# Gated cross-attention block: attention two groups ahead, narrow TensorE tiles for scores and values

## The chip, the cores and the metric

The kernel runs on one core of one Trainium2 chip. The metric is the device time of the launch in microseconds (us); lower is better.

## The reference

For x of shape (4, 1024, 256) and a context of shape (4, 64, 256) the reference computes, in float32:

```
q = layernorm(x) @ Wq + bq                       # 16 heads of 16
k, v = ctx @ Wk + bk, ctx @ Wv + bv              # 64 keys per batch
w = softmax(where(mask == 0, -1e9, q.k / 4))     # over the 64 keys
x = x + tanh(g_xattn) * ((w.v) @ Wo + bo)
h = gelu(layernorm(x) @ w1[e].T + b1[e])         # expert e = token // 128, hidden 1024
x = x + tanh(g_ffn) * (h @ w2[e].T + b2[e])
```

Expert e owns the 128 tokens e*128 to e*128+127 of each of the 4 batches.

## The kernel before

The work is cut into E = 8 groups, one for each expert. A group is 4 tiles (one per batch) of 128 tokens, 512 tokens in all, and every group goes through attention and then through the feed-forward part (FFN). There is no planner: each engine has its own list of steps, written out by hand, and the engines wait for one another's semaphores. A loop runs over the groups; its `iteration(e, g, more)` does the FFN of group e between the pieces of the attention of g = e + 1, and prepares `x_transposed` and `queries` of g + 1. What stands ahead of the loop does attention of group 0 and `queries(1)`. After the loop the FFN of the last group stands alone.

Large products are made from three float32r products of a high and a low part (`passes`, L398 to L408, which `queries`, `out_projection`, `hidden` and `ffn_out` call): ACT makes the high part from PSUM and DVE the low part, by subtraction. In detail, for one group:

- `scores(g, t)` (L474 to L489): for each tile t eight products with 256 moving columns. The stationary operand is `qT`, 128 rows (64 rows of q's high part, 64 of its low part) by 128 tokens; the moving operand is `keys_hi` and then `keys_lo`, in which each head's 16 rows are kept and the others are zero, so that a full 128-row product gives four heads of 64 keys.
- `maxima` and `shift` on DVE (L868, L877) read the two score banks, `exps` on ACT (L697) works in place in `prob`, which has two buffers for the four tiles.
- `prob_transposed` (L498): eight 128x128 transposes per tile into `trans_ps`, which `prob_out` (L704) copies out.
- `weighted_values(g, t)` (L502 to L509): for each tile eight plain float32 products with `probT` stationary (128 columns) and `vals` moving, 96 columns of which 34 count: 32 values of a pair of heads and the two denominators. `normalise` on DVE takes the reciprocal of the 16 denominators (L887) and multiplies (L889).
- `o_transposed` (L455): eight transposes of `attn`, then `o_hi` and `o_lo`, then `out_projection` and `residual`.
- Layer norms: statistics on DVE, the power -1/2 on POOL (`power`, L281), and `scaled` on DVE (L841).
- FFN: `hidden` fills the two banks `hid_ps` in turn, ACT's `gelu` (L721) writes the SBUF tile `hid`, `h_hi` (L729) and `h_lo` (L906) split it; `ffn_out` (96 products of 256 columns) accumulates in the same two banks, `final` adds to x. POOL splits the weights of the next expert (L298, L302) as SP brings them in, and adds the biases to x.

What sets the order on TensorE around the change is this list:

```
for f in range(3): hidden(e, f)
scores(g, 0)
for f in range(3, 5): hidden(e, f)
scores(g, 1)
for f in range(5, FC): hidden(e, f)
scores(g, 2)
...
```

## Time and profile before

| | |
|---|---|
| median of 3 runs | 408.03 us (407.17 to 410.51) |
| profiled execution: its span, from the first to the last instruction | 409.2 us |
| busy TensorE / VectorE / ScalarE / GpSimd | 390.9 / 314.4 / 228.6 / 221.7 us |
| the same as a share of the span | 96% / 77% / 56% / 54% |
| DMA, mean over the span | 68 GB/s |

The trace gives the span of its execution and no time around it. A share of busy time is an average over stages; TensorE's busy time is modelled from the starts of its instructions, so for its cost the distance from one start to the next is read. PE is TensorE's matmuls and PEld its weight loads, DVE is VectorE, ACT ScalarE, POOL GpSimd, SP the engine that issues the transfers.

### The profile page before, as it was taken

The numbers are of one execution on the slowest core, as the hardware profiler recorded it, in microseconds if no ns is written. First come the engines' busy times: TensorE is split into PE (matmuls) and PEld (weight loads), VectorE is DVE, ScalarE is ACT, GpSimd is POOL, SyncE is SP. The second block draws the span as 40 slices with busy tenths as digits, with TensorE's granted clock in tenths as the row PEclk, the third lists the DMA queues.
The fourth block names the chain that finished last, engine by engine and source line by source line (L and its number), as shares of the span: only waits on it lengthen the run. The fifth ranks groups of instructions, "written<-read, shape, count | busy, mean of one in ns | idle before, by whom it ended". The sixth has DMA issues, their size and how long they took to land.

```text
span 409.2 us, 7979 instructions
## 1 busy us (share of the span) xinstructions
PE 390.9 (96%) x2716; PEld 355.6 (87%) x2716; DVE 314.4 (77%) x632; ACT 228.6 (56%) x342; POOL 221.7 (54%) x273
## 2 busy tenths in 40 slices
PE   4989879999999999999999999999999999998997
PEld 4778758999889988999889988999889998898887
DVE  3999878597887789687986789687896789745461
ACT  1587266833876357833777346843767346841560
POOL 4679286055940869045950859035950859430740
PEclk9999979999999999999999999999999999999899
DMA  5940202102130021302130021302120021330101
GB/s 172 332 183 13 92 1 66 50 2 104 51 115 0 6 96 51 115 0 103 51 115 0 0 103 51 115 0 103 51 103 13 0 103 51 117 104 1 51 2 51
DMA packets 7742, 28.02 MB, mean 68 GB/s; under 512 B 1648, under 2 KB 3056, under 8 KB 5680
## 3 DMA queue, kind: packets, MB, share of 16 engines
q1 hardware_dynamic: 7728, 27.84, 18.9%
q8 instruction: 8, 0.13, 0.1%
q14 instruction: 6, 0.05, 0.0%
HBM read 23.65 MB, written 4.19 MB: 68 GB/s over the span
## 4 chain that ended last, share of the span: by engine, by line
issue 44%; POOL 26%; PE 19%; DVE 6%; POOLq 1%; DMA 1%; ACT 1%; SPq 1%; DVEq 0%
POOL w_lo L302 13%; POOL xs L290 4%; PE hid_ps L400 3%; PE hid_ps L405 3%; PE hid_ps L408 3%; PE attn_ps L507 3%; POOL rstd L281 3%; POOL xs L326 3%; POOL w_hi L298 3%; PE trans_ps L498 2%; PE score_ps L408 1%; DVE norm L841 1%; DMA xs<-in_x 1%; PE score_ps L400 1%; PE score_ps L405 1%
## 5 line engine op out<-in xcount | busy, mean ns | idle before, releaser
L281 POOL TENSOR_TENSOR rstd<-var_eps,minus_half 128x2 f32<-128x2 f32 x32 | 23.3, 745 | 154.3 <-DVE var_eps L832 154.2
L302 POOL TENSOR_TENSOR w_lo<-w_raw,w_hi 128x512 fp32r<-128x512 f32 x64 | 88.4, 1410 | 0.0
L906 DVE TENSOR_TENSOR hT_lo<-hid,hT_hi 128x512 fp32r<-128x512 f32 x64 | 61.1, 977 | 15.5 <-ACT hT_hi L729 15.3
L400 PE MATMUL hid_ps<-w_hi,hT_hi 128*128 128x256 f32 x240 | 71.3, 297 | 0.0
L408 PE MATMUL hid_ps<-w_hi,hT_lo 128*128 128x256 f32 x240 | 68.4, 285 | 0.0
L405 PE MATMUL hid_ps<-w_lo,hT_hi 128*128 128x256 f32 x240 | 68.3, 285 | 0.0
L721 ACT ACTIVATE hid<-hid_ps,b_sb 128x512 f32<-128x512 f32 x64 | 44.1, 689 | 34.4 <-DVE hT_lo L906 18.3
L507 PE MATMUL attn_ps<-vals,probT 128*128 128x96 f32 x512 | 60.4, 274 | 0.0
L507 PEld LDWEIGHTS attn_ps<-vals,probT 128*128 128x128 f32 x512 | 59.1, 192 | 0.0
L400 PE MATMUL hid_ps<-fT_hi,w_hi 128*128 128x512 f32 x128 | 52.8, 413 | 0.9 <-ACT fT_hi L715 0.7
L704 ACT ACTIVATE probT<-trans_ps 128x512 f32<-128x512 f32 x64 | 34.8, 595 | 28.3 <-PE trans_ps L498 27.7
L298 POOL TENSOR_SCALAR w_hi<-w_raw 128x512 fp32r<-128x512 f32 x64 | 45.0, 730 | 6.7 <-DMA w_raw<-in_w 5.2
L400 PEld LDWEIGHTS hid_ps<-w_hi,hT_hi 128*128 128x128 f32 x240 | 46.5, 194 | 0.3
L405 PEld LDWEIGHTS hid_ps<-w_lo,hT_hi 128*128 128x128 f32 x240 | 46.5, 194 | 0.2
L408 PEld LDWEIGHTS hid_ps<-w_hi,hT_lo 128*128 128x128 f32 x240 | 46.3, 193 | 0.0
L405 PE MATMUL hid_ps<-fT_lo,w_hi 128*128 128x512 f32 x112 | 44.5, 398 | 0.0
L408 PE MATMUL hid_ps<-fT_hi,w_lo 128*128 128x512 f32 x112 | 44.2, 395 | 0.0
L692 ACT ACTIVATE qT<-score_ps,bq_sb 64x512 fp32r<-64x512 f32 x32 | 21.9, 683 | 37.3 <-PE score_ps L404 30.4
L729 ACT ACTIVATE hT_hi<-hid 128x512 fp32r<-128x512 f32 x64 | 40.5, 632 | 2.0
L868 DVE TENSOR_REDUCE smax<-score_ps 128x8 f32<-128x512 f32 x60 | 38.5, 682 | 0.4
L877 DVE TENSOR_TENSOR prob<-score_ps,smax 128x512 f32<-128x512 f32 x60 | 38.4, 680 | 0.0
L841 DVE TENSOR_SCALAR norm<-xs,stat,rstd 128x256 f32 (+1 forms) x64 | 35.6, 604 | 1.6 <-POOL rstd L281 0.9
(128 smaller groups left out, 823.9 us busy)
## 6 DMA issues: line engine op xcount, KB each, us to landing
w_raw<-in_w SPq DMA_DIRECT2D x16, 1024.0 KB, 4.8
out<-xs SPq DMA_DIRECT2D x7, 512.0 KB, 2.6
xs<-in_x SPq DMA_DIRECT2D x1, 3072.0 KB, 15.3
xs<-in_x SPq DMA_DIRECT2D x2, 512.0 KB, 5.2
b_sb<-in_b SPq DMA_DIRECT2D x8, 128.0 KB, 4.7
out<-xs SPq DMA_DIRECT2D x1, 384.0 KB, 2.3
probT<-in_ctx SPq DMA_DIRECT2D x1, 256.0 KB, 3.8
prob<-in_wk SPq DMA_DIRECT2D x1, 256.0 KB, 4.4
```

What stands on the lines that cost most here:

```text
L298: gp.tensor_scalar(hi[:, part], w_raw[:, part], 1.0, 0.0, ALU.mult, ALU.add).then_inc(hi_parts, 1)
L302: last = gp.tensor_tensor(lo[:, part], w_raw[:, part], hi[:, part].bitcast(F32), ALU.subtract)
L400: mm(o, w_hi, m_hi, start=start, stop=False)
L405: mm(o, w_hi, m_lo, start=False, stop=False)
L408: return mm(o, w_lo, m_hi, start=False, stop=stop)
L507: last = mm(attn_ps[t % 2][:, j * PW:j * PW + PVN], probT[:, t % 2, j, :], vals[:, t, j * PW:j * PW + PVN], start=True, stop=True)
L721: activation(hid[:, f % 2, :], hid_ps[f % 2][:, :], ACT.Gelu, bias=b1_bias(e, f)).then_inc(gelu_done, 1)
L729: activation(hT_hi[:, f, :], hid[:, f % 2, :], ACT.Copy).then_inc(h_hi_ready, 1)
L841: v.tensor_scalar(norm[:, t, :], xg[:, t, :], stat2[:, n, t, 0:1], rstd[:, n, t:t + 1], ALU.subtract, ALU.mult).then_inc((xn_ready, x1n_re ...
L868: v.tensor_reduce(smax[:, t % 2, c * HG:(c + 1) * HG], bank[c][:, :].rearrange("p (h k) -> p h k", k=K), AX_X, ALU.max).then_inc(max_done, 1)
L877: v.tensor_tensor(prob[:, t % 2, c * TOK:(c + 1) * TOK].rearrange("p (h k) -> p h k", k=K), bank[c][:, :].rearrange("p (h k) -> p h k", k= ...
L906: v.tensor_tensor(hT_lo[:, f, :], hid[:, f % 2, :], hT_hi[:, f, :].bitcast(F32), ALU.subtract).then_inc(h_ready, 1)
```

## The change

- The loop runs one group deeper: `iteration(e, a, g, n, core, more)` does the FFN of e, the output projection, residual and second layer norm of a = e + 1, scores to values of g = e + 2, and layer norm and queries of n = e + 3. What stands ahead of the loop does attention of groups 0 and 1 and the queries of group 2; the last FFN but one runs with no attention beside it but `out_projection` and `f_transposed` of the last group.
- Scores are eight plain float32 products per tile with 32 rows and 128 moving columns, on four row tiles of the array that write to four banks (`score_ps` and `trans_ps`). `q_out` copies q once (128x512); `q_hi`, `q_lo`, the high and low keys and what made them are gone.
- Values are 16 plain float32 products per tile, with `vals` or `counted` stationary (32 columns) and `probT` moving (128 columns), on four column tiles. They come out transposed, with the denominators repeated for each of the 32 rows, so that `o_transposed` is gone and the reciprocal covers 256 elements where it covered 16.
- `prob` has four buffers. `gelu` works in place in PSUM over the four banks `hid_ps` and `attn_ps`; `hid` is gone. `h_lo` reads PSUM.
- `scaled` moves from DVE to ACT, as x * rstd + bias, and POOL computes that bias in four more small operations per layer norm.
- The load of x's first group is issued from ACT's queue where it was the fifth transfer that SP issued.

The core of the diff:

```diff
-qT = sb("qT", [P, C * 2, TOK], F32R)
-oT_hi, oT_lo = qT[:, 0:C, :], qT[:, C:2 * C, :]
-prob = sb("prob", [P, 2, H * K])
+qT = sb("qT", [P, C, TOK])
+oT_hi = sb("oT_hi", [P, C, TOK], F32R)
+oT_lo = sb("oT_lo", [P, C, TOK], F32R)
+prob = sb("prob", [P, B, H * K])
...
-keys_hi = sb("keys_hi", [P, B, C, HG, K], F32R)
-keys_lo = sb("keys_lo", [P, B, C, HG, K], F32R)
-vals = sb("vals", [P, B, (PAIRS - 1) * PW + PVN])
+keys = sb("keys", [P, B, C, 2, K])
+vals = sb("vals", [P, B, PAIRS, PW])
+counted = sb("counted", [P, PW])
...
+score_two = stack.enter_context(nc.psum_tensor("score_ps", [P, 2, TOK], F32))
+trans_two = stack.enter_context(nc.psum_tensor("trans_ps", [P, 2, TOK], F32))
+hid_two = stack.enter_context(nc.psum_tensor("hid_ps", [P, 2, TOK], F32))
+attn_two = stack.enter_context(nc.psum_tensor("attn_ps", [P, 2, TOK], F32))
+score_ps, trans_ps, hid_ps, attn_ps = ([two[:, i, :] for i in range(2)] for two in (score_two, trans_two, hid_two, attn_two))
+score_banks, spare_banks, side_banks = (score_two, trans_two), (hid_two, attn_two), (score_two, hid_two)
+h_banks = hid_ps + attn_ps
...
+def keys_part(side):
+    return (keys[:, :, :, side, :], kT.rearrange("p c b k -> p b c k"), parity[:, side:side + 1])
+def place(pair):
+    return pair % JJ * C + pair // JJ
...
+        for half in range(2):
+            tiles = slice(half * 2, half * 2 + 2)
+            pool.wait_ge((rstd1_ready, rstd2_ready)[n], g * 2 + half + 1)
+            gp.tensor_tensor(mean_rstd[:, n, tiles], stat2[:, n, tiles, 0], rstd[:, n, tiles],
+                             ALU.mult).then_inc((product1_ready, product2_ready)[n], 1)
+        for half in range(2):
+            tiles = slice(half * 2, half * 2 + 2)
+            pool.wait_ge((product1_ready, product2_ready)[n], g * 2 + half + 1)
+            gp.tensor_tensor(bias_ln[:, n, tiles], zeros[:, tiles], mean_rstd[:, n, tiles],
+                             ALU.subtract).then_inc((bias1_ready, bias2_ready)[n], 1)
...
+    def iteration(e, a, n, core, more):
         split_w2(e)
+        if not core:
+            power(a, 1)
+        pool.wait_ge(h_ps_ready, e * FC + FC)
+        split_w1(a)
         if more:
-            power(g + 1, 0)
-        pool.wait_ge(h_ps_ready, e * FC + FC)
-        split_w1(g)
-        power(g, 1)
+            power(n, 0)
+        if core:
+            power(a, 1)
         if more:
-            add_bo(g + 1)
-        add_b2(g)
-    with pool.Fori(0, E - 2) as i:
-        iteration(i, i + 1, True)
-    iteration(E - 2, E - 1, False)
+            add_bo(n)
+        add_b2(a)
...
-    def scores(g, t, bank=score_ps, before=1):
+    def scores(g, t, banks=score_banks, before=1):
+        if t >= before:
+            pe.wait_ge(shifted, g * (B * C) + (t - before) * C + C)
+        if t == 0:
+            pe.wait_ge(q_ready, g * C + C)
         for c in range(C):
-            if t >= before:
-                pe.wait_ge(shifted, g * (B * C) + (t - before) * C + c + 1)
-            if t == 0:
-                pe.wait_ge(q_ready, g * (C * 2) + c * 2 + 2)
-            for side in range(2):
-                heads = slice(side * HG // 2, (side + 1) * HG // 2)
-                o = bank[c][:, side * TOK // 2:(side + 1) * TOK // 2]
-                q = qT[:, c * 2 + side, t * P:(t + 1) * P]
-                mm(o, q, keys_hi[:, t, c, heads, :].rearrange("p h k -> p (h k)"), start=True, stop=False)
-                last = mm(o, q, keys_lo[:, t, c, heads, :].rearrange("p h k -> p (h k)"), start=False, stop=True)
-            last.then_inc(s_ps_ready, 1)
-    def prob_transposed(g, t):
+            for jj in range(JJ):
+                rows = slice(jj * 2 * HD, (jj + 1) * 2 * HD)
+                last = mm(banks[jj // 2][:, jj % 2, c * P:(c + 1) * P], qT[rows, c, t * P:(t + 1) * P],
+                          keys[rows, t, c, :, :].rearrange("p a k -> p (a k)"), start=True, stop=True)
+        last.then_inc(s_ps_ready, 1)
...
-    def weighted_values(g, t):
+    def weighted_values(g, t, first=False):
         pe.wait_ge(pT_ready, g * (B * C) + t * C + C)
-        if t >= 2:
+        if not first or t >= 2:
             pe.wait_ge(o_ready, g * B + t - 1)
-        for j in range(PAIRS):
-            last = mm(attn_ps[t % 2][:, j * PW:j * PW + PVN], probT[:, t % 2, j, :], vals[:, t, j * PW:j * PW + PVN],
-                      start=True, stop=True)
+        bank = attn_ps[t % 2]
+        for c in range(C):
+            for weights, at in ((None, 0), (counted[:, :], D)):
+                for j in range(QUADS):
+                    pair = c * QUADS + j
+                    lhs = vals[:, t, pair, :] if weights is None else weights
+                    last = mm(bank[j * PW:(j + 1) * PW, at + c * P:at + (c + 1) * P], lhs, probT[:, t % 2, place(pair), :],
+                              start=True, stop=True)
         last.then_inc(pv_ready, 1)
-    def o_transposed(g):
-        transposes(trans_ps, attn, o_ready, g * B, oT_ps_ready)
-    def out_projection(g):
...
-        if f >= 2:
-            pe.wait_ge(gelu_done, e * FC + f - 1)
+        if f == 2:
+            pe.wait_ge(o_ready, E * B if isinstance(e, int) and e > E - 3 else (e + 2) * B)
+        if f >= 4:
+            pe.wait_ge(h_ready, e * FC + f - 3)
...
-                pe.wait_ge(gelu_done, e * FC + FC - 1 + t)
+                pe.wait_ge(h_ready, e * FC + 5 + t)
...
+    def iteration(e, a, g, n, core, more):
+        hidden(e, 0)
+        hidden(e, 1)
+        if core:
+            scores(g, 0)
+        for f in range(2, 5):
             hidden(e, f)
+        if core:
+            scores(g, 1)
         for f in range(5, FC):
             hidden(e, f)
+        if core:
+            scores(g, 2)
+            ffn_out(e, 0, 0, FC)
+            scores(g, 3)
+            ffn_out(e, 1, 0, FC)
+            prob_transposed(g, 0)
+            out_projection(a)
+            prob_transposed(g, 1)
+            weighted_values(g, 0)
+            ffn_out(e, 2, 0, 2)
+            prob_transposed(g, 2)
+            weighted_values(g, 1)
+            ffn_out(e, 2, 2, 4)
+            if more:
+                pe.wait_ge(x1_ready, a * C + C)
+                x_transposed(n)
+            prob_transposed(g, 3)
+            weighted_values(g, 2)
+            if more:
+                queries(n)
+            ffn_out(e, 2, 4, FC)
+            weighted_values(g, 3)
+            pe.wait_ge(pT_ready, g * (B * C) + B * C)
+            f_transposed(a)
+            ffn_out(e, 3, 0, FC)
+        else:
+            out_projection(a)
+            for t in range(B - 1):
+                ffn_out(e, t, 0, FC)
+            f_transposed(a)
+            ffn_out(e, B - 1, 0, FC)
+    with pe.Fori(0, E - 3) as i:
+        iteration(i, i + 1, i + 2, i + 3, True, True)
+    iteration(E - 3, E - 2, E - 1, E, True, False)
+    iteration(E - 2, E - 1, E, E, False, False)
...
+    act.dma_start(xs[:, 0:B * D], x[0, :, :]).then_inc(x0_loaded, 16)
...
-    def q_hi(g):
+            activation(xT_hi[:, c, :], banks[c], ACT.Copy).then_inc(xT_hi_ready, 1)
+    def q_out(g):
         for c in range(C):
             act.wait_ge(q_ps_ready, g * C + c + 1)
-            for side in range(2):
-                rows = half_rows(side)
-                activation(qT[rows, c * 2 + side, :], score_ps[c][rows, :], ACT.Identity,
-                           bias=bq_sb[rows, c:c + 1]).then_inc(q_hi_ready, 1)
+            activation(qT[:, c, :], score_ps[c][:, :], ACT.Identity, bias=bq_sb[:, c:c + 1]).then_inc(q_ready, 1)
     def exps(g, t):
         act.wait_ge(shifted, g * (B * C) + t * C + C)
-        activation(prob[:, t % 2, :], prob[:, t % 2, :], ACT.Exp).then_inc(p_ready, 1)
+        activation(prob[:, t, :], prob[:, t, :], ACT.Exp).then_inc(p_ready, 1)
...
-    def o_hi(g):
-        for c in range(C):
-            act.wait_ge(oT_ps_ready, g * C + c + 1)
-            activation(oT_hi[:, c, :], trans_ps[c][:, :], ACT.Copy).then_inc(oT_hi_ready, 1)
+    def o_hi(g, half):
+        act.wait_ge(o_ready, g * B + half * 2 + 2)
+        part = slice(half * D, half * D + D)
+        activation(oT_hi[:, :, part], oT[:, :, part], ACT.Copy).then_inc(oT_hi_ready, 1)
...
+    def scaled(g, n):
+        xg = group(g)
+        norm = (norm_x, norm_f)[n]
+        for t in range(B):
+            if t % 2 == 0:
+                act.wait_ge((bias1_ready, bias2_ready)[n], g * 2 + t // 2 + 1)
+            activation(norm[:, t, :], xg[:, t, :], ACT.Identity, scale=rstd[:, n, t:t + 1],
+                       bias=bias_ln[:, n, t:t + 1]).then_inc((xn_ready, x1n_ready)[n], 1)
     def gelu(e, f):
         act.wait_ge(h_ps_ready, e * FC + f + 1)
-        if f >= 2:
-            act.wait_ge(h_ready, e * FC + f - 1)
-        activation(hid[:, f % 2, :], hid_ps[f % 2][:, :], ACT.Gelu,
+        activation(h_banks[f % 4], h_banks[f % 4], ACT.Gelu,
...
+    def iteration(e, a, g, n, core, more):
         nc.scalar.preload_act_table(ACT.Gelu)
         for f in range(FC):
             gelu(e, f)
             h_hi(e, f)
+        if core:
+            nc.scalar.preload_act_table(ACT.Exp)
+            for t in range(B):
+                exps(g, t)
+            prob_out(g, 0)
+            prob_out(g, 1)
+            if more:
+                scaled(n, 0)
+            prob_out(g, 2)
+            if more:
+                x_hi(n)
+            prob_out(g, 3)
+            if more:
+                q_out(n)
+            scaled(a, 1)
+            o_hi(g, 0)
+            f_hi(a)
+            o_hi(g, 1)
...
+        if t == 0:
+            dve.wait_ge(oT_ready, g * 2)
         if t >= 2:
             dve.wait_ge(o_ready, g * B + t - 1)
         dve.wait_ge(pv_ready, g * B + t + 1)
-        pairs = attn_ps[t % 2][:, 0:PAIRS * PW].rearrange("p (j n) -> p j n", n=PW)
-        v.reciprocal(rden[:, t % 2, :].rearrange("p (j a) -> p j a", a=2), pairs[:, :, 2 * HD:PW]).then_inc(rden_done, 1)
+        v.reciprocal(rden[:, t % 2, :], attn_ps[t % 2][:, D:2 * D]).then_inc(rden_done, 1)
         dve.wait_ge(rden_done, g * B + t + 1)
-        v.tensor_tensor(attn[:, t, :].rearrange("p (j a d) -> p j a d", a=2, d=HD),
-                        pairs[:, :, 0:2 * HD].rearrange("p j (a d) -> p j a d", a=2),
-                        rden[:, t % 2, :].rearrange("p (j a) -> p j a", a=2).unsqueeze(3).to_broadcast([P, PAIRS, 2, HD]),
-                        ALU.mult).then_inc(o_ready, 1)
-    def residual(g):
-        dve.wait_ge(xb_ready, g + 1)
+        v.tensor_tensor(oT[:, :, t * P:(t + 1) * P], attn_ps[t % 2][:, 0:D].rearrange("p (c t) -> p c t", c=C),
+                        rden[:, t % 2, :].rearrange("p (c t) -> p c t", c=C), ALU.mult).then_inc(o_ready, 1)
...
-        v.tensor_tensor(hT_lo[:, f, :], hid[:, f % 2, :], hT_hi[:, f, :].bitcast(F32), ALU.subtract).then_inc(h_ready, 1)
+        v.tensor_tensor(hT_lo[:, f, :], h_banks[f % 4], hT_hi[:, f, :].bitcast(F32), ALU.subtract).then_inc(h_ready, 1)
...
+    def iteration(e, a, g, n, core, more):
         h_lo(e, 0)
+        if core:
+            maxima(g, 0)
         h_lo(e, 1)
+        if core:
+            shift(g, 0)
         h_lo(e, 2)
         h_lo(e, 3)
         h_lo(e, 4)
+        if core:
+            maxima(g, 1)
         h_lo(e, 5)
+        if core:
+            shift(g, 1)
         h_lo(e, 6)
         h_lo(e, 7)
+        if core:
+            maxima(g, 2)
+            shift(g, 2)
+            final(e, 0)
+            maxima(g, 3)
+            shift(g, 3)
+            if more:
+                stats(n, 0)
+            final(e, 1)
+            residual(a)
+            stats(a, 1)
+            normalise(g, 0)
+            normalise(g, 1)
+            if more:
+                x_lo(n)
+            normalise(g, 2)
+            normalise(g, 3)
+            f_lo(a)
+            final(e, 2)
+            o_lo(g, 0)
+            o_lo(g, 1)
+            final(e, 3)
```

## Rows read from the trace of the kernel before

**Rows 1.** The page, part 1: busy us, share of the span, instructions.

```profile
PE 390.9 (96%) x2716; PEld 355.6 (87%) x2716; DVE 314.4 (77%) x632; ACT 228.6 (56%) x342; POOL 221.7 (54%) x273
```

**Rows 2.** Stretches of the span: length, busy us (count) by engine, granted clock (PEclk), DMA.

```profile
core 0: us, PE busy (x) PEld busy (x) DVE busy (x) ACT busy (x) POOL busy (x), PEclk, DMA share, GB/s
0.00:59.40 59.40, 46.35 (x276) 39.92 (x277) 47.58 (x108) 30.11 (x52) 37.93 (x68) 0.97 0.38 136
59.40:105.50 46.10, 45.96 (x328) 42.49 (x327) 35.18 (x73) 26.61 (x40) 22.59 (x27) 0.97 0.15 50
197.90:244.10 46.20, 46.08 (x334) 42.48 (x333) 37.95 (x77) 27.41 (x41) 25.54 (x29) 1.00 0.16 60
382.70:409.20 26.50, 23.64 (x150) 21.12 (x148) 11.34 (x13) 10.60 (x17) 9.32 (x9) 0.99 0.10 41
```

**Rows 3.** TensorE in order of time: start us, us, line, product, count.

```profile
197.93 0.40 PE L400 MATMUL hid_ps<-fT_hi,w_hi 128*128 128x512 f32 x1
...
202.03 0.28 PE L487 MATMUL score_ps<-keys_hi,qT 128*128 128x256 f32 x1
...
202.99 0.40 PE L400 MATMUL hid_ps<-fT_hi,w_hi 128*128 128x512 f32 x1
...
216.65 1.03 PE L498 MATMUL trans_ps<-ident,prob 128*128 128x128 f32 x8
217.44 0.36 PE L400 MATMUL hid_ps<-w_hi,hT_hi 128*128 128x256 f32 x1
...
218.93 1.92 PE L507 MATMUL attn_ps<-vals,probT 128*128 128x96 f32 x16
220.64 0.36 PE L487 MATMUL score_ps<-keys_hi,qT 128*128 128x256 f32 x1
...
222.54 3.71 PE L507 MATMUL attn_ps<-vals,probT 128*128 128x96 f32 x32
...
244.12 0.40 PE L400 MATMUL hid_ps<-fT_hi,w_hi 128*128 128x512 f32 x1
```

**Rows 4.** TensorE in order of time, ahead of the loop.

```profile
14.28 0.97 PE L455 MATMUL attn_ps<-ident,norm 128*128 128x128 f32 x6
15.19 2.05 PE L426 MATMUL trans_ps<-ident,probT 64*128 64x128 f32 x16
...
24.06 0.36 PE L487 MATMUL score_ps<-keys_hi,qT 128*128 128x256 f32 x1 [0.97 <-DVE qT L857]
...
27.07 1.89 PE L447 MATMUL attn_ps<-prob,probT 128*128 128x256 f32 x8
28.61 0.47 PE L487 MATMUL score_ps<-keys_hi,qT 128*128 128x256 f32 x1
```

**Rows 5.** VectorE, one period: busy us, mean ns of one, idle before and its releaser.

```profile
L906 DVE TENSOR_TENSOR hT_lo<-hid,hT_hi 128x512 fp32r<-128x512 f32 x8 | 7.7, 987 | 1.0 <-ACT hT_hi L729 1.0
L868 DVE TENSOR_REDUCE smax<-score_ps 128x8 f32<-128x512 f32 x8 | 5.1, 681 | 0.0
...
L841 DVE TENSOR_SCALAR norm<-xs,stat,rstd 128x256 f32 x8 | 4.5, 613 | 0.1
L857 DVE SCALAR_TENSOR_TENSOR qT<-score_ps,bq_sb,qT 64x512 fp32r<-64x512 f32 x4 | 3.0, 750 | 0.1
...
L889 DVE TENSOR_TENSOR attn<-attn_ps,rden 128x256 f32<-128x256 f32 x4 | 1.7, 424 | 0.1
...
L887 DVE RECIPROCAL rden<-attn_ps 128x16 f32<-128x16 f32 x4 | 1.0, 251 | 1.8 <-PE attn_ps L507 1.8
```

**Rows 6.** ScalarE, one period, columns as before.

```profile
L692 ACT ACTIVATE qT<-score_ps,bq_sb 64x512 fp32r<-64x512 f32 x4 | 2.7, 684 | 5.5 <-PE score_ps L404 4.4 <-PE score_ps L408 1.1
```

**Rows 7.** ScalarE and GpSimd ahead of the loop, columns as before.

```profile
L656 ACT ACTIVATE hid<-score_ps 128x256 f32<-128x256 f32 x2 | 0.8, 384 | 7.9 <-PE score_ps L419 7.9
...
L281 POOL TENSOR_TENSOR rstd<-var_eps,minus_half 128x2 f32<-128x2 f32 x6 | 4.4, 753 | 13.4 <-DVE var_eps L832 13.3
...
L270 POOL TENSOR_TENSOR twin_of<-head_of 128x4 f32<-128x4 f32 x1 | 0.2, 203 | 0.1
```

More of the change, by code:

```diff
@@ L595, in _ @@
[L595 removed]
+            scores(1, 0, side_banks)
             pe.wait_ge(wo_ready, 1)
[L597 to L603 removed]
+            pe.wait_ge(pT_ready, B * C)
+            out_projection(0, trans_ps)
+            scores(1, 1, side_banks)
+            pe.wait_ge(x1_ready, C)
+            scores(1, 2, side_banks)
+            f_transposed(0)
+            pe.wait_ge(fT_ready, C)
@@ L662, in context_out @@
                 last.then_inc(ctx_sb_ready, 1)
-            def keys_high(half, heads):
-                for h in heads:
-                    block, rows, mine = keys_hi_part(half, h)
-                    last = activation(block, rows, ACT.Copy, scale=mine)
-                last.then_inc(keys_hi_ready, 1)
             def values_out(half):
@@ L946, in _ @@
             last.then_inc(bv_ready, 1)
+            x_lo(0, attn_ps)
             dve.wait_ge(wk_loaded, 32)
@@ L993, in _ @@
-            scaled(0, 1)
-            q_lo(1, range(1))
+            maxima(1, 0, side_banks)
+            residual(0, trans_ps, range(1))
+            o_lo(0, 1)
+            shift(1, 0, side_banks)
+            residual(0, trans_ps, range(1, 2))
+            stats(0, 1)
+            maxima(1, 1, side_banks)
+            shift(1, 1, side_banks)
+            maxima(1, 2, side_banks)
             f_lo(0)
-            q_lo(1, range(1, 4))
+            shift(1, 2, side_banks)
             dve.wait_ge(x_loaded, 16)
-            def iteration(e, g, more):
+            stats(2, 0)
@@ L1018, in iteration @@
-                if more:
-                    stats(g + 1, 0)
-                normalise(g, 1)
-                normalise(g, 2)
-                if more:
-                    x_scaled(g + 1)
-                final(e, 1)
-                normalise(g, 3)
-                o_lo(g)
-                if more:
-                    x_lo(g + 1)
-                residual(g)
-                final(e, 2)
-                scaled(g, 1)
-                if more:
-                    q_lo(g + 1, range(1))
-                f_lo(g)
```

447 lines of the change are left out of this document (185 added, 262 removed).

## The prediction

> **What bounds the kernel now.** I read the page's part 1 first: TensorE is busy for 390.9 us, 96% of the span, VectorE for 314.4 [rows 1]. Next the stretches: in one period of the loop, 46.2 us, TensorE is busy for 46.08 at full clock, VectorE for 37.95, ScalarE for 27.41, GpSimd for 25.54; ahead of the loop it is busy for 46.35 of 59.4 us, so 13 us are idle there [rows 2]. Last TensorE in order of time: a period runs from 197.93 to 244.12, 46.19 us, back to back [rows 3]. So the loop costs what TensorE's instructions cost, and no engine beside it ends a wait. Seven periods, what is ahead of them (59.4) and the lone last FFN (26.5) make the span of 409.2 us; the sum is made against this. The median of the runs, 408.03, lies 1.2 us under it.
>
> **The parts that TensorE gives up.** All from starts [rows 3]:
> - Scores: 202.03 to 202.99, 0.96 us for a tile, 3.84 for a group.
> - Values: 218.93 to 220.64, and about 0.08 more in the gap after the first product behind it: 1.79 for a tile, 7.16 for a group. Each float32 product is two records there (8 products, x16), with 0.112 us from start to start ((3.71 - 1.92) / 16).
> - Transposes of the attention output: as the eight at 216.65, 0.79 and 0.08 behind them, 0.87 for a group.
>
> That is 11.87 us of 46.2. What stays is 34.3, by the pace of the rows: `hidden` 10.9 (18 products of 512 columns from 197.93 to 202.03, 0.228 each, 48 of them), `ffn_out` 11.5 and `out_projection` 2.9 (96 and 24 products of 256 columns at 0.12, as the scores), `queries` 2.8, transposes of the probabilities 3.5, of x and f 0.9 each, the rest edges.
>
> **What it takes on.** The trace shows no product on a 32-row or 32-column tile, so I bound it. A score tile is 8 float32 products, 16 records, each with a weight load of 128 columns: single file 16 x 0.112 = 1.79 us, four side by side 0.45. A value tile is 16 products, 32 records, each moving 128 columns. Eight float32 records of 256 columns took 1.54 us from the first start to the next product and 1.89 to the end of the last [rows 4], 0.19 to 0.24 each, so 128 columns cost about 0.11: single file 3.5 us, four side by side 0.88. The nearest row by shape (64 rows used of 128) is at 15.19, all 16 records on the same rows, so it shows single file and says nothing of neighbours. It does show what a change of shape costs: the full transposes before it end at 15.25, its 16 records end at 17.24, 1.99 us where 16 x 0.112 is 1.79 [rows 3, 4]. So 0.20 us is lost on going in, I assume as much on coming out, and a group has eight such blocks: 3.2 us (bounds 0 and 0.4 for a block).
>
> I take four side by side. The reason is the work itself: four consecutive products use different rows (or columns), different banks and different operands, and already now the load of the next product runs beside the matmul (PEld busy 42.5, PE 46.1 of 46.2 us [rows 2]). It is a choice, not a reading. Group: scores 4 x (0.45 + 0.4) = 3.4, values 4 x (0.88 + 0.4) = 5.1, transposes 0; 8.5 against 11.87, so -3.4 us.
>
> The Trainium skill (TensorEngine Tiling, Tiling Modes) says that a change of tiling mode drains the array; by that rule the 0.20 us is no accident, and this case's trace agrees, 0.20 us once. The skill (TensorE: Matmul & The Clock Gate, Part 3) gives 3.07 times for four row tiles; by that the score tile would be 0.58 instead of 0.45, 0.5 us more a group. No run here shows it.
>
> **The engines beside it.**
> - VectorE, per period [rows 5]: the eight `h_lo` read PSUM instead of two SBUF tiles; at 0.68, as L868 with 512 elements from PSUM, they are about 5.2 busy for 7.7: -2.5 (bounds -2.5 and 0). `scaled` -4.5, `q_lo` -3.0. The reciprocal goes from 16 to 256 elements: at L889's pace 0.42 each, +0.7; but 16 elements take 0.251, where 256 ordinary ones take 0.424 and 512 take 0.681 (1.0 ns each, 0.17 fixed): 5 ns an element gives 1.5 us each, +5.0. I take +5.0, the reading of the reciprocal's own row. Sum 37.95 - 10.0 + 5.0 = 33, under the period. Covered by TensorE's products.
> - ScalarE: eight `scaled`, each like the 128x256 activation of 0.38 [rows 7], +3.1; q in two copies of about 0.69 instead of four [rows 6], -1.4; 27.4 becomes 29. Covered.
> - GpSimd: eight operations on two elements more per period, 0.20 (L270) to 0.75 (L281) each [rows 7], +1.6 to +6; 25.5 becomes 27 to 32. In program order they sit behind `split_w1` and ahead of the adds of bo and b2; for them `final(e, 0)` of the next period waits, half a period later. Covered, and about 2 us longer until `scaled` may start, which lies a group ahead.
> - SP loses one issue of about 0.6 us ahead of the weights, ACT's queue gains it, with nothing before it there. Nothing.
> - Four `prob` buffers take away the wait of `shift` for the transposes, which never stopped TensorE: nothing.
>
> **New waits in the loop.** `scores(g, 3)` needs the shifts of tile 2. Behind the last `hidden` VectorE has `h_lo` 7, two maxima and two shifts of 0.68, done about 4.7 us later; TensorE reaches it after a score tile and an FFN tile (24 products, 2.9), 3.7: 1.0 us of waiting, and queued behind it is everything up to the transposes. `queries(n)` waits for `x_lo(n)`, which stands behind two slow `normalise` (1.9 each): 0.3. `hidden(e+1, 1)` waits for `final(e, 3)`, behind `f_lo` and two `o_lo`: 0.4. Together +1.7 (bounds 0 and 4).
>
> Period: 46.2 - 3.4 + 1.7 = 44.5; 43 if the waits do not show.
>
> **Ahead of the loop and at the end.** The prologue takes on group 1's attention and group 2's queries, for TensorE 3.4 + 3.5 (transposes) + 5.1 + 0.9 + 2.8 = 15.7 us, and group 0 gets 3.4 cheaper: 46.4 becomes 58.7 busy. Gone are the key preparation and `q_lo`, for which the first scores waited 0.97 us at 24.06 [rows 4]. VectorE had 47.6 of 59.4 us busy [rows 2]; about 19 leave it (keys, q, `scaled`, `kT` splits), about 24 come (group 1's softmax at 2.5 a tile, and slow reciprocals). With idle time of 12 to 18 us the prologue takes 71 to 77; I take 74. The period of e = 5 has no x_transposed and queries (3.7 less): 41. That of e = 6 has no attention beside it: 10.9 + 11.5 + 2.9 + 0.9 + 1.5 of waits = 27.7. The last FFN 26.5.
>
> Sum: 74 + 5 x 44.5 + 41 + 27.7 + 26.5 = 391.7; with 43 instead of 44.5, 384. The waits were read from program order with lengths rounded up, so I take 0.7 of their 1.7 us, a period of 43.5: 386.7, less 1.2 to the median, **386 us**.
>
> **Rivals.**
> 1. *The two halves of a float32 product keep their tile.* Both records of a product use the same 32 rows, and matmuls start in order; then the second half waits for the first, and only that half overlaps its neighbour. Price: one half (0.11) a product. Scores 8 x 0.11 + 0.11 + 0.4 = 1.4, values 16 x 0.11 + 0.11 + 0.4 = 2.3 a tile: 14.7 a group against 11.87, +2.8, 6.2 over the forecast. Eight groups: about 431, the waits above being hidden then: slower. It decides from the point where the two blocks of a tile together, without the changes of shape, take over 2.17 us ((11.87 - 3.2) / 4). For it: nothing in the trace overlaps two matmuls. Against: nothing shows they can't. Chance 0.25. The skill (the same page, Part 3) has matmuls in strict program order, which speaks for this rival; the 0.112 us from start to start in program order agree with it.
> 2. *As 1, with free changes of shape*: -3.2 x 8, about 406, within 1%. 0.08.
> 3. *Single file altogether*: 4 x (1.79 + 3.5 + 0.8) = 24.4, +12.5 a group, about 500. 0.05.
> 4. *The tiles are cheap, and the softmax chain becomes the bound*: VectorE with 33 us in a period of 43 and the order of `normalise`, `x_lo`, `f_lo`, `o_lo` behind one another; 2 to 3 us more a period and a prologue of 80: 396 to 410. 0.10. For it: `normalise` is twice as long.
> 5. *The changes of shape cost nothing*: 26 us off the forecast, about 362. 0.12.
>
> **Numbers.** Forecast 0.40 (375 to 396). The range leaves out rival 3 and the edges of the rest: 364 to 431. Within 1% of 408, about what a measurement of this kernel can tell from no change, means 404 to 412. Faster: 0.40 + 0.12 + 0.07 of rival 4 = 0.59; same: 0.08 + 0.02 + 0.01 = 0.11; slower: 0.25 + 0.05 = 0.30.
>
> **What would show it.** A score block of about 0.85 us and a value block of about 1.3 from the first start to the next product of full width; 1.4 and 2.3 for rival 1. A gap of 0.2 us at each edge. Reciprocals of 1.5 us (0.42 if I am wrong). A wait of TensorE for `shift` ahead of `scores(g, 3)`. `h_lo` at 0.68. A period of 43 to 44.5 us. I am wrong if the two halves do not overlap, or if VectorE is busy all through the second half of the period.

## The result, and the profile after

The changed kernel takes 398.01 us, median of four runs (397.09 to 399.01), against 409.27 (407.17 to 410.61) for the kernel before in the same rounds: ratio 0.974, 95% interval 0.970 to 0.977. It is faster, by 11 us where 22 were forecast. The profiled execution has a span of 395.6 us; its sum follows the forecast's terms. Stages are cut at the first product of each `hidden(e, 0)`.

| stage | forecast | measured |
|---|---|---|
| ahead of the loop | 74 | 84.15 |
| periods e = 0 to 4 | 5 x 43.5 | 44.76, then 4 x 43.4 |
| period e = 5 | 41 | 39.3 |
| period e = 6 | 27.7 | 26.5 |
| last FFN | 26.5 | 27.2 |
| sum | 386.7 | 395.6 |

So the loop is as forecast; the 8.9 us missing are the 10.2 ahead of it, less 1.2 of small differences behind. The cut makes the miss look smaller than it is. The forecast counted its 59.4 us back from whole periods, but the first `hidden` product of the kernel before starts at 56.25 us. At that cut the forecast is 70.9 (74 - 3.15) against 84.15, 13.3 us short, and its first period is 46.7 against 44.76. Part 1 of the page, against [rows 1]:

```profile
PE 357.3 (90%) x3420; PEld 305.9 (77%) x3420; DVE 281.4 (71%) x527; ACT 236.3 (60%) x375; POOL 208.9 (53%) x326
```

The stretches, columns as in [rows 2]:

```profile
0.00:84.10 84.10, 58.50 (x600) 47.51 (x600) 55.45 (x114) 39.89 (x67) 45.21 (x87) 0.90 0.27 97
84.10:128.90 44.80, 42.27 (x426) 36.15 (x420) 35.52 (x65) 30.42 (x48) 17.38 (x29) 1.00 0.15 51
172.30:215.70 43.40, 42.20 (x420) 36.14 (x420) 34.48 (x65) 29.29 (x47) 24.72 (x37) 1.00 0.17 63
368.30:395.60 27.30, 22.93 (x147) 20.49 (x145) 7.95 (x13) 10.10 (x16) 10.34 (x13) 1.00 0.22 77
```

In the first line TensorE is busy for 58.5 us, as the forecast's 58.7; but it is idle for 25.6 and not for 12 to 18, at a mean clock of 0.90. That the busy time agrees is in part luck: up to 56.25 us the kernel before has 43.2 us busy, so that the forecast's terms give 55.5 there (43.2 + 15.7 - 3.4), and about 11.5 of the 58.5 us lie in stretches with a granted clock of 0.50 (33 to 39 and 60 to 69 us). The third line is a steady period: VectorE 34.5, ScalarE 29.3, GpSimd 24.7 us, against 33, 29 and 27 to 32 forecast.

The narrow blocks on TensorE, in order of time, as [rows 3]. A score tile, then a value tile:

```profile
218.61 0.40 PE L411 MATMUL hid_ps<-fT_hi,w_lo 128*128 128x512 f32 x1
218.94 0.38 PE L486 MATMUL score_ps<-keys,qT 32*128 32x128 f32 x2
218.95 0.38 PE L486 MATMUL trans_ps<-keys,qT 32*128 32x128 f32 x2
219.15 0.28 PE L486 MATMUL score_ps<-keys,qT 32*128 32x128 f32 x2
...
219.59 0.51 PE L403 MATMUL attn_ps<-fT_hi,w_hi 128*128 128x512 f32 x1
219.94 0.40 PE L408 MATMUL attn_ps<-fT_lo,w_hi 128*128 128x512 f32 x1
```

```profile
198.44 0.43 PE L513 MATMUL attn_ps<-probT,vals 128*32 128x128 f32 x8
198.68 0.40 PE L513 MATMUL attn_ps<-probT,counted 128*32 128x128 f32 x8
198.90 0.40 PE L513 MATMUL attn_ps<-probT,vals 128*32 128x128 f32 x8
199.12 0.40 PE L513 MATMUL attn_ps<-probT,counted 128*32 128x128 f32 x8
199.45 0.39 PE L403 MATMUL hid_ps<-w_hi,hT_hi 128*128 128x256 f32 x1
199.67 0.28 PE L408 MATMUL hid_ps<-w_lo,hT_hi 128*128 128x256 f32 x1
```

The two tiles that write `score_ps` and the two that write `trans_ps` start within 0.02 us of each other (a float32 product is two records, or passes; four tiles start four of them), and each further set of four passes follows after 0.1 to 0.2 us. From the last full product to the second one behind the block 1.33 us pass (218.61 to 219.94), 0.46 of which two products of 512 columns would take (0.23 each): the block costs 0.87 us, forecast 0.85. The value block: 1.01 from its start to the next product, 0.10 in the first gap behind (0.22 for 0.12), 0.1 ahead (the eight transposes in front take 0.97 for 0.87): 1.2, forecast 1.28. Rival 1 (the halves keep their tile) wanted 1.4 and 2.3.

TensorE's longest waits ahead of the loop: us in total, times, longest.

```profile
PE score_ps L486 <- DVE prob L900: 6.7, 3, 4.7
PE attn_ps L416 <- DVE mcol L844: 6.3, 1, 6.3
PE trans_ps L403 <- DVE oT_lo L945: 3.3, 2, 2.8
PE trans_ps L499 <- ACT probT L721: 3.0, 1, 3.0
PE trans_ps L499 <- DVE fT_lo L884: 1.8, 1, 1.8
PE attn_ps L460 <- DVE prob L900: 1.7, 1, 1.7
```

The mask (`mcol`) was 4.8 us before. `prob` and `probT` are the softmax of groups 0 and 1, `oT_lo` is the attention output of group 0 and `fT_lo` the input of its FFN. VectorE around the wait of 4.7 us, in order of time:

```profile
56.56 1.40 DVE L866 BATCH_NORM_STATS2 stat<-xs 128x6 f32<-128x256 f32 x4
...
58.62 0.68 DVE L893 TENSOR_REDUCE smax<-score_ps 128x8 f32<-128x512 f32 x1
59.22 0.68 DVE L893 TENSOR_REDUCE smax<-hid_ps 128x8 f32<-128x512 f32 x1
59.82 0.68 DVE L900 TENSOR_TENSOR prob<-score_ps,smax 128x512 f32<-128x512 f32 x1
60.42 0.68 DVE L900 TENSOR_TENSOR prob<-hid_ps,smax 128x512 f32<-128x512 f32 x1
```

The scores of tile (1,1) were complete at 56.5; their maxima start at 58.62, behind the statistics of group 0's second layer norm. TensorE stands until 61.24. Four theories for the missing 10 us: **A**, the reciprocals of 1.75 us; **B**, the order written on VectorE and ScalarE; **C**, the load of x0, now first on ScalarE's queue, delays the mask; **D**, named only after the first runs, VectorE's own work for group 1's softmax, with no FFN beside it.

### The profile page after: what moved, and what is told of

The parts are those of the page before. It is cut to its first block, busy times and chain, and to the rows that moved or that the text cites. A ratio compares the mean times of both kernels' runs of the same rounds, so it can differ in the third digit from the quotient of the medians.

```text
span 395.6 us, 9295 instructions
## 1 busy us (share of the span) xinstructions
PE 357.3 (90%) x3420; PEld 305.9 (77%) x3420; DVE 281.4 (71%) x527; ACT 236.3 (60%) x375; POOL 208.9 (53%) x326
## 4 chain that ended last, share of the span: by engine, by line
PE 59%; DVE 21%; issue 7%; ACT 4%; POOL 4%; DMA 2%; DVEq 1%; POOLq 0%; SPq 0%; ACTq 0%
PE hid_ps L403 8%; DVE rden L912 7%; PE hid_ps L408 6%; PE hid_ps L411 6%; PE score_ps L403 5%; PE score_ps L411 4%; PE score_ps L408 4%; PE trans_ps L499 4%; PE attn_ps L513 4%; PE score_ps L486 3%; DVE prob L900 3%; PE attn_ps L403 3%; PE attn_ps L411 3%; PE attn_ps L408 3%; DVE smax L893 3%
## 5 line engine op out<-in xcount | busy, mean ns | idle before, releaser
L912 DVE RECIPROCAL rden<-attn_ps 128x256 f32<-128x256 f32 x32 | 56.1, 1753 | 23.3 <-PE attn_ps L513 23.1
L335 POOL TENSOR_TENSOR xs<-xs,b_g 128x256 f32 (+1 forms) x32 | 22.6, 737 | 39.5 <-ACT norm_f L741 39.2
L714 ACT ACTIVATE prob<-prob 128x1024 f32<-128x1024 f32 x32 | 32.5, 1052 | 17.8 <-DVE prob L900 17.7
L499 PE MATMUL trans_ps<-ident,prob 128*128 128x128 f32 x256 | 36.0, 287 | 4.8 <-ACT probT L721 3.0
L929 DVE TENSOR_TENSOR hT_lo<-hid_ps,hT_hi 128x512 fp32r<-128x512 f32 x32 | 22.1, 690 | 23.6 <-ACT hT_hi L754 23.6
L499 PEld LDWEIGHTS trans_ps<-ident,prob 128*128 128x128 f32 x256 | 30.6, 148 | 6.6 <-ACT prob L714 3.2
L486 PE MATMUL score_ps<-keys,qT 32*128 32x128 f32 x248 | 23.6, 311 | 12.7 <-DVE prob L900 11.9
L746 ACT ACTIVATE hid_ps<-hid_ps,b_sb 128x512 f32<-128x512 f32 x32 | 21.2, 662 | 20.6 <-PE hid_ps L407 11.9
L929 DVE TENSOR_TENSOR hT_lo<-attn_ps,hT_hi 128x512 fp32r<-128x512 f32 x32 | 21.9, 687 | 10.0 <-ACT hT_hi L754 10.0
L403 PE MATMUL hid_ps<-fT_hi,w_hi 128*128 128x512 f32 x64 | 27.2, 424 | 0.7
```

Source lines behind the costliest of these rows:

```text
L403: mm(o, w_hi, m_hi, start=start, stop=False)
L486: last = mm(banks[jj // 2][:, jj % 2, c * P:(c + 1) * P], qT[rows, c, t * P:(t + 1) * P], keys[rows, t, c, :, :].rearrange("p a k -> p (a ...
L499: last = nc.tensor.transpose(trans_ps[c][:, j * P:(j + 1) * P], prob[:, t, spot * P:(spot + 1) * P], ident[:, :])
L714: activation(prob[:, t, :], prob[:, t, :], ACT.Exp).then_inc(p_ready, 1)
L912: v.reciprocal(rden[:, t % 2, :], attn_ps[t % 2][:, D:2 * D]).then_inc(rden_done, 1)
L929: v.tensor_tensor(hT_lo[:, f, :], h_banks[f % 4], hT_hi[:, f, :].bitcast(F32), ALU.subtract).then_inc(h_ready, 1)
```

## The experiments

Ratios are to the kernel before, in the same rounds (medians of 408.2 to 409.3 us), with the 95% interval; "first `hidden`" ends the part ahead of the loop and is read from one profiled execution, as is the period. Kernels with the changed kernel's order of stages there (it, e3, e13 and e7) gave 84.15, 84.66, 84.08 and 83.51, e12 and e15, which are alike there, 77.0 and 78.96: differences under 1 to 2 us are not told by it. A second spread lies at the end: the last FFN took 27.2 to 27.9 us in the six profiled executions with a granted clock of 1.00 there (the changed kernel, e1, e6, e7, e10, e14) and 29.0 to 29.4 in the seven with 0.93 or 0.94 (e3, e4, e5, e11, e12, e13, e15). So a whole time holds 2 us that belong to no edit.

| run | median us | ratio | first `hidden` | period |
|---|---|---|---|---|
| changed kernel | 398.0 | 0.974 (0.970 to 0.977) | 84.15 | 43.4 |
| e1_recip16 | 390.3 | 0.952 (0.947 to 0.957) | 83.2 | 42.6 |
| e5_x0_on_sp | 397.0 | 0.970 (0.966 to 0.974) | 82.9 | 43.4 |
| e6_order | 393.5 | 0.961 (0.957 to 0.965) | 79.8 | 43.4 |
| e10_order2_sp | 392.5 | 0.960 (0.955 to 0.966) | 78.2 | 43.4 |
| e11_order2_recip16 | 385.8 | 0.942 (0.935 to 0.949) | 76.5 | 42.55 |
| e14_short_softmax | 387.8 | 0.948 (0.940 to 0.955) | 72.8 | 43.4 |
| e3_rows_in_turn | 400.0 | 0.976 (0.971 to 0.981) | 84.7 | 43.5 |
| e13_cols_in_pairs | 399.5 | 0.976 (0.969 to 0.984) | 84.1 | 43.5 |
| e4_cols_in_turn | 437.6 | 1.069 (1.062 to 1.077) | 92.0 | 48.6 |
| e7_split_scores | 407.1 | 0.996 (0.992 to 1.000) | 83.5 | 44.4 |
| e12_loop_waits | 391.4 | 0.956 (0.951 to 0.960) | 77.0 | 43.1 |
| e15_shift_first | 390.2 | 0.954 (0.949 to 0.958) | 79.0 | 42.6 |

**Sixteen reciprocals of 256.**

```diff
-v.reciprocal(rden[:, t % 2, :], attn_ps[t % 2][:, D:2 * D])
+v.reciprocal(rden[:, t % 2, 0:16], attn_ps[t % 2][:, D:D + 16])
...
```

> Leaves out 240 of the 256 reciprocals of a tile: the reciprocal takes 16 denominators and the multiply spreads these over the 256 outputs, so the values are wrong and the work is otherwise the same. The reciprocal was 1.75 us in the changed kernel; with 16 elements about 0.25, so 1.5 us less on VectorE eight times ahead of the loop. Theory A (the slow reciprocals made the 10 us that the prologue takes over the forecast): first `hidden` at 74 to 77 instead of 84.15, the whole 388 to 391. Theory B (the written order on VectorE and ScalarE made it, work standing behind the statistics and normalisation of group 0): only the four reciprocals of group 0 and part of those of group 1 lie on the path, first `hidden` at 79 to 82, the whole 393 to 396. In the loop both expect the period to stay at 43.2 to 43.4, since TensorE sets it.

The first `hidden` came 0.9 us earlier, less than either theory expected: A is out in the order as it is. The whole, 390.3, does lie in A's 388 to 391, but through the loop: the periods e = 0 to 6 are 6.3 us shorter together, one period 42.6, which neither expected. TensorE's step from the last `ffn_out` product to the first `hidden` product is 0.12 us where it was 0.38 (171.97 to 172.35), and the wait of 0.3 for `xT_lo` is gone. So about 0.6 of the 0.8 us were two short waits behind the reciprocals, in the second half of VectorE's period.

**x0 back on SP.**

```diff
-act.dma_start(xs[:, 0:B * D], x[0, :, :]).then_inc(x0_loaded, 16)
...
 sp.dma_start(ctx_sb, ctx).then_inc(ctx_loaded, 16)
+sp.dma_start(xs[:, 0:B * D], x[0, :, :]).then_inc(x0_loaded, 16)
```

> The first load of x goes back to the fifth place of SP's queue, as before the change; nothing else. Theory C (the 512 KB load, now first on ScalarE's queue, holds up the mask's small loads, and the first product moved from 4.82 to 6.27 us): the mask lands at 4.5 us again, the first product starts at 4.8, the whole is 1.0 to 1.5 us shorter if the mask leads to the path. Rival: the path ahead of the loop goes through x0 and the weights, and then x0 lands 0.6 to 1 us later and the whole is the same or 0.5 us longer.

First `hidden` 1.26 us earlier, the wait for `mcol` 4.7 us instead of 6.3, the median 1.0 lower. That the mask is late holds: the wait is 4.7 or 4.8 us in all five later runs with x0 on SP's queue, and 6.0 to 6.3 in the seven kernels with x0 on ScalarE's. Its worth for the whole is less sure: 1.3 us is within the spread of this reading, and executions with the same mean clock (0.978) took 396.5 to 397.0 us against 397.1 to 397.3.

**Another order ahead of the loop.** VectorE's part (ScalarE's, GpSimd's and TensorE's follow it):

```diff
 maxima(1, 0, side_banks)
-residual(0, trans_ps, range(1))
 o_lo(0, 1)
 shift(1, 0, side_banks)
-residual(0, trans_ps, range(1, 2))
-stats(0, 1)
+residual(0, trans_ps)
 maxima(1, 1, side_banks)
 shift(1, 1, side_banks)
+stats(0, 1)
 maxima(1, 2, side_banks)
-f_lo(0)
 shift(1, 2, side_banks)
-dve.wait_ge(x_loaded, 16)
-stats(2, 0)
...
```

> The same instructions ahead of the loop in another order: the statistics of group 2 come at 38.9 us, where VectorE is idle, and not at 67; the statistics of group 0's second normalisation come behind the shifts of tile (1,1); the exponentials and the copies of (1,0) and (1,1) no longer stand behind `scaled(0,1)` and `f_hi(0)` on ScalarE; f is transposed at the end. Theory B (order): the waits of 4.7 us ahead of scores(1,2), 1.8 us ahead of prob_transposed(1,0) and 3.0 us ahead of prob_transposed(1,2) shrink, first `hidden` at 77 to 80 instead of 84.15, the whole 391 to 394. Theory A (slow reciprocals): the waits turn up again behind `normalise(1,0)` to `normalise(1,3)`, first `hidden` at 82 to 84, the whole 396 to 398.

4.3 us earlier, and the kernel 4.5 us faster: B, within its range, for somewhat under half of the 10 us. The first period grew by 0.6 us: VectorE does two more instructions in it (67 for 65), and TensorE waits 0.5 us more there, for `hT_lo`.

**Both, and the order pushed further** (TensorE, then VectorE), then the same with the cut of the reciprocals.

```diff
+weighted_values(0, 3)
 pe.wait_ge(shifted, 4 * C)
 queries(1)
-weighted_values(0, 3)
 scores(1, 0, side_banks)
...
 stats(1, 0)
+dve.wait_ge(x_loaded, 16)
+dve.wait_ge(bias1_ready, 4)
+stats(2, 0)
 maxima(0, 0)
```

> The version that the runs so far point to: x0 back on SP's queue, the order of e6_order, and beyond it weighted_values(0,3) ahead of queries(1) (it stood 2.8 us behind them, and the last normalisation of group 0 with it), the statistics of group 2 in VectorE's idle stretch at 24.9 to 27.5 us, and o_hi(0,0) ahead of the copies of q. Same instructions, nothing left out. Theory B (the written order made the long start): first `hidden` at 75.5 to 77 instead of 84.15 (1.26 from e5_x0_on_sp, 4.3 from e6_order, 2 to 3 new), the whole 389.5 to 391.5. Theory A (the slow reciprocals hold it at any order): first `hidden` at 78 to 79, the whole 392 to 393.

> e10_order2_sp with the cut of e1_recip16 on top: it leaves out 240 of the 256 reciprocals of a tile. In the old order the cut gave 0.9 us ahead of the loop and 0.8 us a period. If the reciprocals are hidden ahead of the loop by TensorE and by the order: first `hidden` within 1 us of e10_order2_sp. If the new order has laid the chain of the four normalisations bare: first `hidden` 2 to 4 us earlier than in e10_order2_sp. The period 42.6 in either case, the whole 5 to 9 us under e10_order2_sp.

78.2, and 392.5 in all: outside theory B's ranges and inside theory A's, and only 0.4 us better than the two gains added (84.15 - 1.26 - 4.3 = 78.6). So the further moves gave nothing that this reading can tell. The waits for `shift` went up to 9.6 us; what I took off one place came back there. A as the whole answer does not hold either: the cut gives 1.7 us, between its two cases. The stretch from 49 us to the loop says why (columns as [rows 2]; the new order, then the next run):

```profile
49.00:78.20 29.20, 22.00 (x284) 17.79 (x282) 25.06 (x41) 18.28 (x30) 14.93 (x23) 0.94 0.01 2
```

```profile
49.00:72.80 23.80, 20.86 (x285) 17.02 (x283) 17.82 (x42) 17.84 (x30) 13.95 (x22) 1.00 0.01 2
```

VectorE is busy for 25.06 of 29.2 us in the first. The second line is **group 1's softmax cut to an eighth** on VectorE:

```diff
-maxima(1, 0, side_banks)
+maxima(1, 0, side_banks, 1, 1)
...
-shift(1, 0, side_banks)
+shift(1, 0, side_banks, 1, 1)
```

> e10_order2_sp with the maxima and the shifts of group 1 on one eighth of the columns (64 instead of 512 a side): the rest of them is left out, about 0.45 us less for each of 16 VectorE instructions. Theory D (what is left of the long start is VectorE: busy for 25.1 of the 29.2 us from 49 to 78.2, the four scores of group 1 sharing one set of banks and having no FFN beside them): first `hidden` 4 to 6 us earlier, 72 to 74. Rival (the chain through transposes, copies and the small operations of GpSimd holds it): at most 1.5 us earlier, 76.5 to 78.

7.2 us less VectorE work, 5.35 us earlier, within D's 4 to 6 and far from its rival's 1.5. D holds: with the order mended, VectorE's softmax work sets the time of the second half. Part of the 5.35 may be the granted clock, which is 1.00 for 0.94 in these lines; that was not taken apart.

**What the narrow tiles rest on.** Three orders of the same products.

```diff
-for c in range(C):
-    for jj in range(JJ):
+for jj in range(JJ):
+    for c in range(C):
```

> The eight products of a score block in another order: the two of the same 32-row tile follow each other (tile 0 twice, tile 1 twice, ...) instead of going round the four tiles. Same work, nothing left out. If a tile overlaps only with other tiles and the queue is kept in order: half of the neighbours are on the same tile, the block takes about 1.3 us instead of 0.87, 0.4 us more for each of 32 blocks, 24 of them on TensorE's full stretches: 408 to 412. If the overlap has nothing to do with which tile is used (a narrow product is simply short): 398, the same.

```profile
219.56 0.39 PE L486 MATMUL score_ps<-keys,qT 32*128 32x128 f32 x2
219.59 0.39 PE L486 MATMUL trans_ps<-keys,qT 32*128 32x128 f32 x2
219.78 0.28 PE L486 MATMUL score_ps<-keys,qT 32*128 32x128 f32 x2
219.81 0.28 PE L486 MATMUL trans_ps<-keys,qT 32*128 32x128 f32 x2
```

The period stays at 43.47; the 2 us that the median lies higher are not in the periods. In the profiled execution they are in the last FFN, 29.3 us at a clock of 0.94 for 27.2 at 1.00, which the edit does not touch (e13, below, has the same). In program order the first eight passes of the block all go to the two tiles that write `score_ps`; yet `trans_ps` starts 0.03 us behind the first start, so the tiles do not start in program order. The values, four products in a row on a tile:

```diff
-for c in range(C):
-    for weights, at in ((None, 0), (counted[:, :], D)):
-        for j in range(QUADS):
+for j in range(QUADS):
+    for c in range(C):
+        for weights, at in ((None, 0), (counted[:, :], D)):
```

> The sixteen products of a value block in another order: the four of the same 32-column tile follow each other. Same work, nothing left out. The score blocks showed that the order between row tiles does not matter (0.68 instead of 0.66 us from the first start to the next full product), so each tile seems to have a queue of its own that is filled ahead. If the queue of a tile is deeper than four products' eight passes: value block 1.2 us, period 43.4 to 43.6, the whole 398 to 399. If four products are more than it holds: the tiles run one behind the other in part, block 1.5 to 3 us, period up by 1 to 7 us, the whole 405 to 440.

```profile
220.69 0.41 PE L513 MATMUL attn_ps<-probT,vals 128*32 128x128 f32 x2
220.93 0.38 PE L513 MATMUL attn_ps<-probT,counted 128*32 128x128 f32 x2
221.15 0.41 PE L513 MATMUL attn_ps<-probT,vals 128*32 128x128 f32 x4
221.37 0.41 PE L513 MATMUL attn_ps<-probT,counted 128*32 128x128 f32 x4
...
222.77 0.38 PE L513 MATMUL attn_ps<-probT,counted 128*32 128x128 f32 x2
223.08 0.38 PE L403 MATMUL hid_ps<-w_hi,hT_hi 128*128 128x256 f32 x1
```

The counts show it: for 0.46 us one tile runs alone (x2, four passes), then two at a time (x4), and never four (the rows left out have x4, the last of them x2). The block takes 2.39 us for 1.01, the period 5.2 us more, the kernel 7% over the one before. In runs of two:

```diff
 for c in range(C):
-    for weights, at in ((None, 0), (counted[:, :], D)):
-        for j in range(QUADS):
+    for j in range(QUADS):
+        for weights, at in ((None, 0), (counted[:, :], D)):
```

> The changed kernel with the sixteen products of a value block in runs of two on the same 32-column tile (in e4_cols_in_turn it was four). Same work, nothing left out. If about four records (two float32 products) of a tile are taken on ahead while it is busy, as the starts in e3_rows_in_turn and e4_cols_in_turn read: value block 1.0 to 1.05 us from the first start to the next full product, period 43.4 to 43.6. If any run of the same tile blocks the ones behind it: block 1.3 to 1.7 us, period 44.5 to 46.

The block takes 1.05, the period 43.48. So two float32 products of one tile in a row cost next to nothing, and with four the overlap falls from four tiles to two.

**More changes of shape.**

```diff
-hidden(e, 1)
-scores(g, 0)
+scores(g, 0, chunks=range(1))
+hidden(e, 1)
+scores(g, 0, chunks=range(1, C))
...
+scores(g, 1, chunks=range(1))
 hidden(e, 4)
-scores(g, 1)
+scores(g, 1, chunks=range(1, C))
```

> In each period the score blocks of tiles 0 and 1 are cut in two, with one `hidden` of full-width products between the halves: the same products, two more stretches on narrow tiles, four more changes of shape a period. If a change of shape costs 0.2 us (forecast): +0.8 us a period, 44.2 instead of 43.4, about 5 us in all, 403. If the 0.4 us around a block is something else that is paid once for a score tile (a cold pipeline that the two halves share): the period stays at 43.4 to 43.6, 398 to 399.

The period is 44.37, +0.97 for two more narrow stretches. About 0.2 of this is a new wait: the first half of `scores(g, 1)` now comes too early for the shifts of tile 0 (TensorE waits for `prob` twice, 0.9 us in all, where it was once and 0.7). Read as above, half a block costs 0.63 us (175.74 to 176.83, less 0.46), two halves 1.26, a whole block 0.87. So a further stretch costs 0.39 us and a change of shape 0.20, as forecast. The profiled span (401.8) is 6.2 us over the changed kernel's, about what six periods make; the median of twelve runs lies 3.5 us above that execution's own 403.62. The last FFN ran at the full clock in it, which may be 2 us of this; the rest is not explained.

**The waits in the loop**: on top of e10, TensorE and the last part of VectorE (and, ahead of the loop, `stats(0, 1)` and `scaled(0, 1)` one place later); then, on top of that, the shifts of tile 1 ahead of `h_lo(e, 5)`.

```diff
 ffn_out(e, 0, 0, FC)
+ffn_out(e, 1, 0, 2)
 scores(g, 3)
-ffn_out(e, 1, 0, FC)
+ffn_out(e, 1, 2, FC)
...
+ffn_out(e, 2, 4, 5)
 queries(n)
-ffn_out(e, 2, 4, FC)
+ffn_out(e, 2, 5, FC)
...
 o_lo(g, 0)
-o_lo(g, 1)
 final(e, 3)
+o_lo(g, 1)
```

```diff
-h_lo(e, 5)
 shift(g, 1)
+h_lo(e, 5)
```

> On top of e10_order2_sp, nothing left out. In the loop: two products of `ffn_out(e,1)` ahead of scores(g,3), three of `ffn_out(e,2)` ahead of queries(n), and `final(e,3)` ahead of `o_lo(g,1)` on VectorE. Ahead of the loop: the statistics of group 0's second normalisation behind the shifts of tile (1,2). If the three waits that the forecast named (for the shifts of tile 2, for xT_lo, for final(e,3); 0.7, 0.4 and 0.25 us in the changed kernel) are the whole of what VectorE costs TensorE in a period: 42.3 instead of 43.4 us, first `hidden` at 77.3, the whole 385 to 387. If the waits only move to the next product that needs VectorE: period 43.0 to 43.4, the whole 389 to 392.

> On top of e12_loop_waits, nothing left out: VectorE does the shifts of tile 1 ahead of h_lo(e,5), not behind it. The wait of 0.7 us a period that e12_loop_waits left alone lies ahead of scores(g,2): the shifts of tile 1 stand behind h_lo(e,5), and that waits 0.35 us for ScalarE's copy of h and takes 0.6 itself. If this order is the cause: the wait is gone, period 42.3 to 42.5 instead of 43.07, the whole 3 to 4 us shorter, 387 to 388.5. If h_lo(e,5) is then late for `hidden(e,8)`'s place or the output products: the wait moves there, period 43.0 to 43.2, the whole the same as e12_loop_waits, 391.

The first took 0.35 us of the period: 43.1, and 391.4 in all, its second case. What stayed was the wait of 0.7 us, and it lies ahead of `scores(g, 2)`, not of `scores(g, 3)`. The second took 0.47: the wait is gone, and the period, 42.6, lies just above its first case. Its waits in one period:

```profile
PE trans_ps L500 <- DVE prob L902: 0.3, 1, 0.3
PE score_ps L487 <- DVE prob L902: 0.2, 1, 0.2
```

Half a microsecond of waits is left. The median fell by 1.2 us only, where six periods make 2.8; in the profiled executions 2.0 were lost ahead of the loop, with one order there and a granted clock of 0.70 against 0.78 from 60 to 75 us. The times of the second fall in two groups: 387.9 and 388.3 us at a mean clock of 0.982, 390.0 to 391.3 at 0.969; those of the first lie 1 to 2 us above them, 389.8 and 390.0 at 0.982 and 0.987, 391.4 to 392.2 at 0.974. At 390.2 us it has the lowest median of the versions with nothing left out, 2% under the changed kernel and 4.6% under the one before (0.949 to 0.958).

## Why the prediction was half right

- **TensorE's parts: right.** 0.87 and 1.2 us a tile against 0.85 and 1.28; a group is 8.3 us, forecast 8.5 and before 11.87. The choice of four tiles side by side was the right one. The split scores priced a change of shape at 0.20 us, as forecast. With it the Trainium skill's rule that a change of tiling mode drains the array (TensorEngine Tiling, Tiling Modes) agrees. In the order of rows in turn, `trans_ps` started 0.03 us behind `score_ps`, ahead of passes that stand before it. The Trainium skill (TensorE: Matmul & The Clock Gate, Part 3) has matmuls in strict program order, which spoke for rival 1; between products on different tiles the measurement differs, and decides.
- **The period: right in size, its waits in part misplaced.** 43.4 against 43.5. The wait put ahead of `scores(g, 3)` (1.0 us) is 0.7 us ahead of `scores(g, 2)`: not the shifts of tile 2 are late, but those of tile 1, which stand behind an `h_lo` that waits for ScalarE. `queries(n)`: 0.3, as forecast. `hidden(e+1, 1)`: 0.1, and 0.26 at `hidden(e+1, 0)`, which was not forecast.
- **The engines beside it: right, but "covered" was not whole.** Reciprocals 1.75 us (forecast 1.5, bounds 0.42), `h_lo` 0.69 (0.68). Without them a period is 0.8 us shorter, where the forecast had put 0.3 (`queries(n)`) on them. GpSimd was not covered in the last FFN: TensorE waits there for its `w_lo`, 1.5 us here and 1.8 to 2.3 in the other runs, where the kernel before had no such wait.
- **The step that failed** is "With idle time of 12 to 18 us the prologue takes 71 to 77; I take 74". It carried over the old idle time of 13 us to a prologue (the part ahead of the loop) that does a second group's attention with no FFN to fill the gaps. TensorE's idle time was 25.6 us. Its busy time was 3 us over the forecast as well, once both are cut at the first `hidden` (58.5 against 55.5), at a mean clock of 0.90 where the kernel before had 0.99. What the runs showed in its place: 4.3 us from the order on VectorE and ScalarE, 5.35 from seven eighths of VectorE's softmax work for group 1, once that order is mended, 1.7 from the reciprocals in that same order, 0.5 to 1.3 from the mask. These overlap and do not add up to a sum, and no run changes the clock alone, so its share stays open. Had I followed VectorE's order from 40 us to the loop with the durations I had, as I did for the loop, four tiles of 2.5 us of softmax and eight `normalise` of 1.9 would have stood on one engine, among work that waits for ScalarE.
- **"SP loses one issue ... Nothing": wrong.** The mask lands 1.6 us later, worth 0.5 to 1.3 us. On the other queue the load of 512 KB goes out ahead of the mask, and the mask lands later; through what the one delays the other was not looked into.
- **Rival 4** had the mechanism, in the wrong stage: the softmax chain became the bound, ahead of the loop (84, not its 80) and not in the period, and the time lies in its 396 to 410.
- **The other stages.** The first period (44.76) has 1.3 us of waits more than the rest. The last stages were 1.7 and 1.2 us cheaper than forecast and 0.7 dearer at the end. With 0.3 in the steady periods these leave 1.2 us of gain. One of the 1.7 is the forecast's own sum: its 41 still stood on a period of 44.5 when the waits had been cut to give 43.5.

## What to carry to other kernels

A software pipeline made one stage deeper pays for the stage once, at the start, with nothing beside it: walk the dependent chain there engine by engine, and do not carry the old idle time over. On narrow tiles, let consecutive products change the tile after two at most (three were not run), and keep the narrow work in few blocks, at 0.4 us for each entry and exit together. Before a difference of 2 us is put down to an edit, compare the granted clock of each stage. In an engine's written order, put what TensorE waits for ahead of what waits for another engine.
